# A recommendation network on one core: table rows fetched one by one by SyncE, weight loads requested by ScalarE, and the order of the last tile

## The diff under test

Two fields of the last tile (both of chunk 11, 256 rows) are fetched by SyncE instead of one, and their row numbers are made at the start. SyncE requests weights 0 to 3 and then begins with the rows; ScalarE requests weights 4 to 17, the three copies of the numeric block and the constants, between its own casts. In the last tile both parts of chunk 11's layer 1 and the bias products of layer 2 are issued ahead of `layer1_last`: chunk 11 in front of the last transpose, the biases behind it.

```diff
-LATE = 1
+LATE = 2
...
             sp.dma_start(cat[:, 0, :], x_cat[0:P, :]).then_inc(cat_in[0], 16)
-            weight(0)
-            weight(1)
-            weight(2)
+            sp.dma_start(raw[:, 0, :], weights[0]).then_inc(raw_in[0], 16)
+            sp.dma_start(late_row[:, :], late_cat).then_inc(late_cat_in, 16)
+            sp.dma_start(raw[:, 1, :], weights[1]).then_inc(raw_in[1], 16)
+            sp.dma_start(raw[:, 2, :], weights[2]).then_inc(raw_in[2], 16)
             sp.dma_start(cat[:, 1:TILES, :], by_tile[:, 1:TILES, :]).then_inc(cat_in[1], 16)
-            sp.dma_start(late_row[:, :], late_cat).then_inc(late_cat_in, 16)
-            weight(3)
-            weight(4)
-            weight(5)
-            sp.wait_ge(num_zeroed, 1)
-            numeric_stacks(0, 2)
-            weight(6)
-            numeric_stacks(2, 3)
-            weight(7)
-            sp.dma_start(consts[:, :], row_consts).then_inc(consts_in, 16)
+            sp.dma_start(raw[:, 3, :], weights[3]).then_inc(raw_in[3], 16)
...
-            for i in range(8, ITEMS):
-                weight(i)
             sp.wait_ge(late_ready, LATE)
             late_rows(0, LATE * P)
...
         def _(act):
+            def weight(i):
+
+                act.wait_ge(lo_made, 2 * (i - RING + 1))
+                act.dma_start(raw[:, i % RING, :], weights[i]).then_inc(raw_in[i % RING], 16)
...
             for c in range(CHUNKS):
                 x_high(0, c)
+                weight(c + RING)
                 if c + 2 <= W1_ITEMS + 1:
                     high_part(c + 2)
+                if c == 1:
+                    act.wait_ge(num_zeroed, 1)
+                    numeric_stacks(0, 1)
+                if c == 2:
+                    numeric_stacks(1, 3)
+                if c == 4:
+                    act.dma_start(consts[:, :], row_consts).then_inc(consts_in, 16)
...
             x_high(1, 0)
+            weight(17)
             high_part(15)
...
             row_numbers(slice(0, FIELDS), 0)
+            late_row_numbers()
             dve.memset(hidden[:, :], 0.0).then_inc(num_zeroed, 1)
...
-                if c == 3:
-                    late_row_numbers()
...
                 for c in range(8, CHUNKS - 1):
-                    step(t, c)
+                    if t < LAST or c < CHUNKS - 2:
+                        step(t, c)
+                if t == LAST:
+
+                    layer1_a(t, CHUNKS - 2)
+                    layer1_b(t, CHUNKS - 2)
+                    turn_rows(t, CHUNKS - 1)
+                    pe.wait_ge(relu2, LAST)
+                    for acc, at in parts:
+                        pe.matmul(acc, pick, num_r[:, at:at + QUARTER], start=True, stop=False)
                 layer1_last(t)
...
-            pe.wait_ge(relu2, LAST)
-            for acc, at in parts:
-                pe.matmul(acc, pick, num_r[:, at:at + QUARTER], start=True, stop=False)
```

More of the change, by code:

```diff
@@ L26 @@
 STACK = 32
+BURST = 32
 NV = K + 2
@@ L75, in deepfm_kernel @@
         ident_r = sb("ident_r", [P, P], F32R)
-        raw = sb("raw", [P, RING, H1])
         w_hi = sb("w_hi", [P, ITEMS, H1], F32R)
         w_lo = sb("w_lo", [P, ITEMS, H1], F32R)
+        raw = sb("raw", [P, RING, H1])
+        out_rows = raw[0:LAST, 0, 0:P]
+        out_last = raw[0:1, 0, P:2 * P]
         num_r = sb("num_r", [P, NCOLS], F32R)
@@ L111, in deepfm_kernel @@
         late_wrap = num_terms[:, :, :].rearrange("p t v -> p (t v)")[0:1, 0:LATE * P]
-        out_rows = raw[0:LAST, 0, 0:P]
-        out_last = raw[0:1, 0, P:2 * P]
         acc1 = [ps(f"acc1_{i}", [P, HALF]) for i in range(2)]
@@ L132, in deepfm_kernel @@
         consts_in = sem("consts_in")
-        raw_in = [sem(f"raw_in{s}") for s in range(RING)]
+        raw_in = [sem(f"raw_in{i}") for i in range(RING)]
         rows_in = [sem(f"rows_in{c}") for c in range(CHUNKS)]
@@ L217, in _ @@
             by_tile = x_cat.rearrange("(t p) f -> p t f", p=P)
[L219 to L230, removed]
@@ L238, in _ @@
-            weight(3)
-            weight(4)
-            weight(5)
-            sp.wait_ge(num_zeroed, 1)
-            numeric_stacks(0, 2)
-            weight(6)
-            numeric_stacks(2, 3)
-            weight(7)
-            sp.dma_start(consts[:, :], row_consts).then_inc(consts_in, 16)
-            numbers = [sp.alloc_register(f"late_number{i}") for i in range(STACK)]
+            sp.dma_start(raw[:, 3, :], weights[3]).then_inc(raw_in[3], 16)
+            numbers = [sp.alloc_register(f"late_number{i}") for i in range(BURST)]
@@ L249, in late_rows @@
             def late_rows(first, end):
-                for n in range(first, min(end, LATE * P)):
-                    if n % STACK == 0:
-                        sp.load(numbers, late_row[0:1, n:n + STACK])
+                for n in range(first, end):
+                    if n % BURST == 0:
+                        sp.load(numbers, late_row[0:1, n:n + BURST])
                     a, p = 2 - LATE + n // P, n % P
                     sp.dma_start(g[p:p + 1, CHUNKS, a * ROW:(a + 1) * ROW],
-                                 table[bass.ds(sp.snap(numbers[n % STACK]), 1), :]).then_inc(late_in, 16)
@@ L257, in _ @@
-            for i in range(8, ITEMS):
-                weight(i)
+                                 table[bass.ds(sp.snap(numbers[n % BURST]), 1), :]).then_inc(late_in, 16)
             sp.wait_ge(late_ready, LATE)
@@ L296, in _, with numeric_stacks @@
         def _(act):
+            def weight(i):
+                act.wait_ge(lo_made, 2 * (i - RING + 1))
+                act.dma_start(raw[:, i % RING, :], weights[i]).then_inc(raw_in[i % RING], 16)
+            def numeric_stacks(k0, k1):
+                for k in range(k0, k1):
+                    n = NSEL0 if k == 1 else NCOLS
+                    act.dma_start(hidden[k * STACK:k * STACK + NROWS, 0:n], numeric[:, 0:n])\
+                      .then_inc(num_in, 16)
             def high_part(i):
@@ L887, in _ @@
             layer1_last(1)
+            parts = [(acc2[:, 0:QUARTER], 0), (xt_ps[0][:, 0:QUARTER], QUARTER)]
             for t in range(2, TILES):
@@ L915, in _ @@
                 for c in range(8, CHUNKS - 1):
-                    step(t, c)
+                    if t < LAST or c < CHUNKS - 2:
[7 more added lines that the diff above has]
+                        pe.matmul(acc, pick, num_r[:, at:at + QUARTER], start=True, stop=False)
                 layer1_last(t)
-            parts = [(acc2[:, 0:QUARTER], 0), (xt_ps[0][:, 0:QUARTER], QUARTER)]
             def part2(c, at):
```

## What the kernel has to compute

```python
lin = bias + x_num @ w_num + lin_cat[fid, x_cat].sum(axis=1)
vn = x_num[:, :, None] * v_num[None, :, :]
vc = v_cat[fid, x_cat]                       # (512, 26, 64)
v = jnp.concatenate([vn, vc], axis=1)
sum_v = v.sum(axis=1)
interactions = 0.5 * (sum_v * sum_v - (v * v).sum(axis=1)).sum(axis=1, keepdims=True)
deep_in = jnp.concatenate([x_num, vc.reshape(vc.shape[0], -1)], axis=1)   # (512, 1677)
h = jax.nn.relu(deep_in @ W1 + b1)           # 1024
h = jax.nn.relu(h @ W2 + b2)                 # 512
h = jax.nn.relu(h @ W3 + b3)                 # 256
return lin + interactions + h @ Wo + bo
```

## The kernel as it stood

| what | value |
| --- | --- |
| median of 3 runs | 152.12 us |
| the profiled execution's own time | 152.38 us |
| its span in the trace | 150.6 us |
| TensorE (PE) busy | 133.2 us, 88% |
| GpSimd (POOL) busy | 99.4 us, 66% |
| VectorE (DVE) busy | 77.8 us, 52% |
| ScalarE (ACT) busy | 60.3 us, 40% |
| requests by GpSimd for rows | 103, mean 956 ns each |
| idle of GpSimd in front of them | 32.8 us, of which 26.5 us "issue" |
| rows fetched one by one by SyncE | 128 |
| granted TensorE clock | full in all 40 slices |

### Profiler output for the unedited kernel

One profiled execution on the slowest core, in us unless ns is written; L12 is line 12 of the kernel. 1 busy time (PEld: TensorE's weight loads), 2 busy tenths in 40 slices (PEclk: granted clock), 3 DMA queues, 4 the chain that ended last, 5 costly groups with the idle time before them and its releaser, 6 DMA issues.

```text
span 150.6 us, 2446 instructions
## 1 busy us (share of the span) xinstructions
PE 133.2 (88%) x647; PEld 103.5 (69%) x647; DVE 77.8 (52%) x221; ACT 60.3 (40%) x162; POOL 99.4 (66%) x110
## 2 busy tenths in 40 slices
PE   0339689879999999999999999987999999789994
PEld 0137467557667788787877888745778887568982
DVE  2434869979678892074375043333470424334723
ACT  4525367497489640322460232223610513125130
POOL 3777777787777777777777777777777777720000
PEclk9999999999999999999999999999999999999999
DMA  4986988887876344243234443342233432420000
GB/s 107 369 272 112 203 260 215 277 306 194 216 250 174 31 29 32 27 28 31 29 24 30 27 29 30 24 32 25 28 33 27 27 27 27 28 20 4 0 0 0
DMA packets 6951, 13.57 MB, mean 90 GB/s; under 512 B 2805, under 2 KB 2938, under 8 KB 6938
## 3 DMA queue, kind: packets, MB, share of 16 engines
q0 software_dynamic: 3296, 3.43, 25.7%
q1 hardware_dynamic: 3642, 9.98, 21.1%
HBM read 13.41 MB, written 0.00 MB: 89 GB/s over the span
## 4 chain that ended last, share of the span: by engine, by line
PE 58%; POOL 15%; DMA 14%; issue 6%; DVE 5%; ACT 1%; POOLq 0%; ACTq 0%
POOL g L290 15%; DMA g<-in_table,rows 12%; PE acc L727 7%; PE acc L730 7%; PE acc L720 7%; PE acc L793 4%; PE acc L790 4%; PE acc L789 4%; PE xt_ps L698 3%; DVE w_lo L468 2%; PE ht_ps L780 2%; PE acc L811 2%; PE acc L742 1%; PE acc L745 1%; PE acc L812 1%
## 5 line engine op out<-in xcount | busy, mean ns | idle before, releaser
L290 POOL DMA_INDIRECT g<-in_table,rows x103 | 98.5, 956 | 32.8 <-issue 26.5
L496 DVE TENSOR_TENSOR x_lo<-xt_ps,x_hi 128x128 fp32r<-128x128 f32 x52 | 14.9, 287 | 47.6 <-ACT x_hi L311 47.4
L311 ACT ACTIVATE x_hi<-xt_ps 128x128 fp32r<-128x128 f32 x52 | 14.3, 275 | 56.6 <-PE xt_ps L698 56.2
L727 PE MATMUL acc<-w_lo,x_hi 128*128 128x512 f32 x90 | 32.6, 443 | 0.0
L720 PE MATMUL acc<-w_hi,x_hi 128*128 128x512 f32 x90 | 29.5, 409 | 0.3 <-ACT x_hi L311 0.3
L730 PE MATMUL acc<-w_hi,x_lo 128*128 128x512 f32 x90 | 28.7, 401 | 0.0
L698 PE MATMUL xt_ps<-ident,g 128*128 128x128 f32 x52 | 14.9, 286 | 8.7 <-DMA g<-in_table,rows 8.6
L299 ACT ACTIVATE w_hi<-raw 128x1024 fp32r<-128x1024 f32 x18 | 19.0, 1053 | 5.6 <-DMA raw<-in_weights 5.5
L730 PEld LDWEIGHTS acc<-w_hi,x_lo 128*128 128x128 f32 x90 | 17.2, 191 | 4.1
L720 PEld LDWEIGHTS acc<-w_hi,x_hi 128*128 128x128 f32 x90 | 16.8, 194 | 4.3 <-ACT x_hi L311 1.0
L468 DVE TENSOR_TENSOR w_lo<-raw,ht_ps 128x512 fp32r<-128x512 f32 x25 | 16.4, 681 | 6.4 <-PE ht_ps L690 5.2
(11 more groups left out here) (130 smaller groups left out, 170.3 us busy)
## 6 DMA issues: line engine op xcount, KB each, us to landing
raw<-in_weights SPq DMA_DIRECT2D x18, 512.0 KB, 5.1
g<-in_table SPq DMA_DIRECT2D x128, 0.3 KB
g<-in_table,rows POOLq DMA_INDIRECT x103, 3.4
hidden<-in_numeric SPq DMA_DIRECT2D x2, 108.1 KB, 5.6
consts<-in_row_consts SPq DMA_DIRECT2D x1, 129.0 KB, 5.5
hidden<-in_numeric SPq DMA_DIRECT2D x1, 100.1 KB, 6.7
cat<-in_x_cat SPq DMA_DIRECT2D x1, 39.0 KB, 5.4
cat<-in_x_cat SPq DMA_DIRECT2D x1, 13.0 KB, 1.7
```

Source lines behind the costliest of these rows:

```text
L290: pool.indirect_dma_start(g[:, slot_of(t, c), a * ROW:(a + 1) * ROW], None, table, bass.IndirectOffsetOnAxis(rows[:, t, 2 * c + a:2 * c + ...
L311: act.activation(x_hi[:, n % SLOTS, :], xt(n), ACT.Copy).then_inc(xhi_done, 1)
L496: dve.tensor_tensor(x_lo[:, n % SLOTS, :], xt(n), x_hi[:, n % SLOTS, :].bitcast(F32), ALU.subtract).then_inc(xlo_done, 1)
L727: pe.matmul(acc[:, :], x_hi[:, n % SLOTS, :], w_lo[:, c, w], start=False, stop=False)
```

## A guess before measuring

GpSimd's serial row requests were taken to pace the kernel, with TensorE's own work deciding after its restart. The terms 0.36 + 0.24 - 0.35 gave 0.25 us gained, for a forecast of 151.9 us, range 151.2 to 153.8 us.

## Timing with the edit

The edit hardly moved the run time (+0.30%).

The changed kernel takes 152.20 us (median of 39 runs, 151.85 to 152.76) and the kernel before 151.74 us in the same comparison (39 runs, 151.26 to 152.54). The ratio is 1.0030, with a 95% interval of 1.0021 to 1.0039: slower by about 0.46 us. The lowest time rose by 0.59 us and the highest by 0.22 us. The profiled execution has a span of 151.0 us (before: 150.6 us); with 152.84 us it took longer than any of the 39 timed ones, and 0.64 us more than their median. The profiled one of the kernel before (152.38 us) lies as far above its median.

What follows compares the result with a forecast made beforehand.

Steps and rivals of the forecast that it cites:

- The step that failed: Last tile, SyncE's row loop: 256 rows take 122 us from near 7 us, ending near 129 us, before chunk 11 is turned.
- the margin of 4 us: Last tile: SyncE's rows end near 129 us, some 4 us before chunk 11 is turned; holds "with little to spare".
- rows landing after 133.5 us: Last tile: SyncE rows landing after 133.5 us would, like a stretched tile 0, end the kernel slower, at 154.0 us.
- The second step that failed: Last tile: chunk 12's 0.36 us wait goes, biases' 0.24 us leave the end, 0.35 us stays open; 0.25 us gained.
- GpSimd's requests pace the kernel up to chunk 10: GpSimd's serial requests set the pace; TensorE still restarts at 131.94 us, only chunk 12 lands a request earlier.
- TensorE was delayed in tile 0: Tile 0: one or two microseconds of delay, taken up by TensorE's idle time, 1.63 us and 1.36 us, together 3.0 us.
- ScalarE issued 14 weights: Start of kernel: ScalarE issues 18 more DMAs at about 0.35 us, 6.3 us, while weights are split and it waits for VectorE.
- The strongest way to end slower: Tile 0: ScalarE's requests stretch it by 5 us, of which 3.0 us are absorbed, and the time is 154.0 us.

## Review

### Why the prediction was wrong

The forecast was 151.9 us, a gain of 0.25 us, with a 58% chance of no difference over 0.5%. The kernel became 0.3% slower (0.46 us, interval 1.0021 to 1.0039). It is within 0.5%, but on the other side. That the 152.20 us lie near the 151.9 us forecast is luck in part: the forecast was reckoned from 152.12 us, and the kernel before took 151.74 us in the comparison, so a gain of 0.25 us would have been 151.49 us there.

**The main cause of the outcome: SyncE's loop over 256 single rows ends too late, and the last tile waits for it.** In the trace the loop runs from 7.97 to 132.21 us, the last row lands 1.80 us after its start, and TensorE turns (transposes) chunk 11 of the last tile at 133.92 us, 1.88 us after chunk 10; without that wait it is 1.54 us. So 0.34 us are lost in this execution, and 0.74 us (2.28 - 1.54) in one, of the changed kernel with the old order of the last tile, in which GpSimd was 0.82 us earlier. The experiment that changed the loop's end alone shows it: with the last 32 rows replaced by one block of fixed rows the ratio to before was 0.9989 (0.9970 to 1.0009) in place of 1.0030, and with 8 DMAs more in the loop it was 1.0275 (1.0224 to 1.0327). With one field by SyncE and all the rest of the change it was 0.9988 (0.9969 to 1.0008). In the traces the wait is the whole loss: with it gone, 6.23 us pass from chunk 10's transpose to the first transposes of layer 1's output, against 6.25 us before. The loop runs at its own pace, so an execution in which GpSimd is quick no longer profits: the fastest of 39 runs rose by 0.59 us, the slowest by 0.22 us.

**The step that failed: SyncE's 256 rows were to take 122 us from near 7 us, and so to end near 129 us, some 4 us before chunk 11 is turned.** Three terms were too small. The loop began at 7.97 us: the row numbers were there at 5.70 us, and SyncE then loaded 32 of them into registers in 2.06 us. It took 124.24 us and not 122: the 60.86 us for 128 rows, counted from the first row's start, hold three such loads, so twice that holds six, where 256 rows hold seven (2.06 to 2.29 us each). And no time was set for the landing: the last row, started at 131.98 us, landed 1.80 us later, at 133.78 us. TensorE would have been ready for chunk 11 at 133.57 us (133.10 + 0.47). Nothing was left of the margin of 4 us. The forecast named rows landing after 133.5 us as a way to end slower, put it beside an end at 154.0 us, and gave it too little weight; rows that landed at 133.78 us cost tenths. The Trainium skill, page "DMA: Bandwidth & Descriptors", section "Anatomy of one DMA — SWDGE (gpsimd) path", gives a fixed cost of about 2.0 us for a DMA issued by GpSimd. SyncE's last row stayed under that in the three traces in which chunk 11 waited for it: 1.80, 1.34 and 1.17 us.

**The second step that failed: the sum for the last tile, "0.36 + 0.24 - 0.35 = 0.25 us gained".** The 0.36 us were the wait for chunk 12 that goes, the 0.24 us the two bias products that leave the end, and the 0.35 us what stays open in the new wait for chunk 12's high part after the biases have filled a part of it. So the biases' 0.24 us were counted twice: as filling that wait and as leaving the end. Counted once, the sum is 0.36 - 0.35 = 0.01 us. The traces say 0.03 us for the new order put alone into the kernel before (6.22 against 6.25 us from chunk 10's transpose to the first transposes of layer 1's output), and 0.02 us with the shortened loop (6.23 us). Both single terms came out larger in total. The order of before without any wait takes 5.72 us, so chunk 12's late landing cost 0.53 us (6.25 - 5.72) and not 0.36; the new order costs 0.51 us (6.23 - 5.72) and not 0.35. Within the 0.51 us the open wait itself was sized rightly: 0.69 us from chunk 12's transpose to the first product, less 0.10 us for the transpose and 0.23 us for the biases, is 0.36 us. Of the rest, 0.11 us is the first product after the idle stretch (0.34 us to the next one and not 0.23).

**What follows for the change: its two parts cure the same wait.** An earlier chunk 12 takes the 0.53 us away by itself, and with the old order of the last tile and the shortened loop the kernel took 151.08 us, ratio 0.9952 (0.9929 to 0.9975). With the old order and the late rows it was 1.0004 (0.9985 to 1.0024): there the early chunk 12 makes up for most of the wait for chunk 11 (0.53 of 0.74 us in the traces). The new order in its place trades a wait for a DMA against a wait for ScalarE of nearly the same length, and gives nothing once the DMA is early. Had SyncE's rows been in time, the change would have come out about even with before: that is the kernel with the shortened loop, 0.9989 (0.9970 to 1.0009).

**What was right.** GpSimd's requests pace the kernel up to chunk 10, which is where TensorE restarts (131.94 before, 132.04 after), and only chunk 12 profits from the request that is gone. TensorE was delayed in tile 0, by 1.05 us at the first product of tile 1 (45.22 to 46.27 us), and gave it back in its idle time: 1.63 us became 0.95 us between 90 and 105 us. ScalarE issued 14 weights at 0.34 us each with no cost to the end that the times show (0.9988 with one field by SyncE). The strongest way to end slower was named as a tile 0 stretched by 5 us; that didn't come.

**What stays open.** The traces give 0.32 us for the last tile (6.57 - 6.25), and the timed runs 0.46 us (0.32 to 0.59 by the interval). The profiled execution of the changed kernel had a late GpSimd and took 152.84 us, longer than all 39 timed ones, so the wait is likely longer in most of them: the shortened loop gained 0.66 us in the medians and 0.34 us in the traces. How often GpSimd is early wasn't counted, nor how far the start of SyncE's loop moves in the timed runs (7.50 to 8.56 us in six traces). The distances also leave out what lies ahead of chunk 10's transpose: from the start of GpSimd's last request for chunk 10 to that transpose it is 3.66 us in the kernel before and 3.63 us in the one with the new order alone, but 3.42 to 3.45 us in the six traces in which ScalarE requests weights. No run shows why, nor whether it is more than chance.

### What to carry to other kernels

When work moves to an engine that was idle, ask for the moment at which it is done and not for its busy time: start, the loop with every load of registers in it, and the landing of the last DMA, against the moment at which the consumer first stands ready. A loop of single-row DMAs kept the same pace in all eight traces, whatever the other engines did, and only its start moved, so it needs a margin for start, loads and landing (here 4 us were not enough), or fewer rows. And when two edits take away the same wait, price them together from one timeline: idle time before, idle time after, each filler counted once.

### What the runs showed of the hardware

SyncE started one row of 260 bytes, its number read from a register, every 0.415 us (the DMA instruction itself 0.225 us), and loaded 32 row numbers into registers in 2.06 to 2.29 us. A loop of 128 rows took 60.86 to 61.08 us in three traces and one of 256 rows 124.04 and 124.24 us in two; where it stood at the start of the kernel it began between 7.50 and 8.56 us. The Trainium skill, page "DMA: Bandwidth & Descriptors", section "Latency and other measured facts", gives a floor of about 600 ns for a `tensor_load`; a load of 32 registers took over three times that here.

In the run with 8 DMAs more TensorE was idle for 3.92 us and then worked at a mean granted clock of 0.59 and 0.56 in two windows of 2 us, near its level of 1.2 GHz, and then again at 2.4 GHz. This cost 1.55 us on top of the wait. The run with the new order alone shows the same in tile 0: idle for 3.98 us up to 21.46 us, then 0.56 between 22 and 24 us, 0.59 between 24 and 26 us, and 1.00 again from 26 us; that execution took 151.66 us, beside a median of 151.73 us of its timed runs, so nothing of it is seen at the end; between 90 and 105 us TensorE had no idle time left (15.00 us busy). The waits of 0.19 to 1.00 us in the last tile of the kernel before and of the changed one left the clock at 1.00.

GpSimd's requests mostly keep a distance of 1.25 us, but the first comes at 3.33 to 3.58 us and some in the first 40 us take longer (up to 1.47 us instead of 0.94), so its last request for chunk 10 stood between 127.37 and 128.59 us in the eight traces, though GpSimd makes the same requests up to there in all of them. Differences of a few tenths of a microsecond can't be read from two spans; distances within one timeline can.
